# Attention over 128 sequences: the softmax shift split by two reductions, the denominators guarded in the evacuation, and the reciprocals broadcast one slot later

## Chip, cores and metric

The kernel runs on one core of one Trainium2 chip. The metric is the device time of one execution in microseconds (us), the median over several runs; lower is better. Engines are named as in the profile: PE is TensorE, DVE VectorE, ACT ScalarE, POOL GpSimd, and SP is SyncE, which here only issues transfers (SPq is its queue). All DMAs of the kernel go through that one queue.

## What is computed

Cross-attention over 128 independent sequences of 128 tokens, 256 features, 16 heads of 16, in float32, then a residual and a normalisation of each row:

```python
Q = jax.nn.relu(queries @ Wq + bq)
K = jax.nn.relu(keys @ Wk + bk)
V = jax.nn.relu(values @ Wv + bv)
...
key_masks = jnp.sign(jnp.abs(jnp.sum(K, axis=-1)))
scores = jnp.einsum('hbqd,hbkd->hbqk', Q_, K_) / d ** 0.5
scores = jnp.where(key_masks[None, :, None, :] == 0.0, NEG, scores)
scores = jnp.where(tril[None, None] == 0.0, NEG, scores)
attn = jax.nn.softmax(scores, axis=-1)
out = jnp.einsum('hbqk,hbkd->hbqd', attn, V_)
out = jax.nn.relu(out @ Wo + bo)
out = queries + out
return (out - mean) / (std + EPS)
```

`mean` and `std` (with n - 1) are those of each row of 256; `queries` is x, `keys` and `values` are ctx.

## The kernel before, in words

The work is a software pipeline written by hand. Time is cut into 152 slots; in slot n each engine does the stages of several sequences at once: the projection of unit n, the scores of sequence n - 7 (`LB`), the transposed scores and exponentials of n - 9 (`LC`), the output projection and residual of n - 16 (`LW`). Four sequences make a group g, and r = n mod 4 is the slot's place in a group; some steps are done once a group, at one r. `run_slots` (L117) writes slots 0 to 23 out, loops over slots 24 to 119 eight at a time, and writes the rest out. The order on each engine is the order of the statements in its own `slot` function, and engines meet only through semaphores: an instruction that waits holds everything behind it on its engine.

Around the change these stages matter.

- **Splitting Q and K into three bf16 parts.** ACT writes `proj`; DVE casts the first part (`first_part`, L710), POOL subtracts (`rest_of`, L908), DVE casts the second part (`second_part`, L716), POOL subtracts again (`third_of`, L916). Once a group POOL also splits the inputs, cT in slot r=1 (L896) and xT in slot r=3 (L892). SP copies the parts into the stacks `stack_q` (six copies, slot r=0) and `stack_k` (six, slot r=1), L357.
- **The softmax shift.** PE makes the scores of one sequence in four chunks (L482, L485); DVE takes the negated row maximum of each (`row_max`, L723), then splits the 16 maxima of each row into two bf16 parts (`shift_of`: a cast L731, a subtraction L733). In the next slot PE transposes them (L519), DVE copies them to SBUF (`shift_rows`, L740), SP copies them into two rows of `stack_q` (L370), and in the slot after that PE's transposed scores (`scores_t`, L496) contain the shift.
- **Denominators.** PE's weighted sum (L510) has, beside each head's 16 values, 16 rows that hold the sum of the exponentials. ACT evacuates it to `o_raw` (L653). Once a group SP gathers the denominators into `den` (L387, slot r=1); DVE guards them against zero (L784) and takes reciprocals (L787), both in slot r=2. SP copies the numerators to `o_all` (L394, four copies), writes the reciprocals to DRAM (L397), waits until they are there, and broadcasts them back into `recip_all` (L403, four copies), all in slot r=2. POOL multiplies (`scale_out`, L925) from slot r=3 on; ACT and DVE split the result (`o_hi` L645, `o_lo` L792 in `out_rest`), PE projects it (`project_out`, L540, L543), and DVE adds the residual and takes statistics (`residual`, L757, L761, L763).
- **Normalisation.** Once a group: DVE's variance (L768, slot r=0), POOL's square root (L934, slot r=0), DVE's `scales` (L773, L776, L778, slot r=1), ACT's normalisation (L678), SP's store (L409, slot r=3).

## Time and profile before

| | us |
|---|---|
| median of 3 runs | 1080.2 |
| lowest, highest | 1075.8, 1081.57 |
| the profiled execution, its own time | 1077.25 |
| its span in the trace | 1075.4 |
| PE busy | 925.0 (86%) |
| DVE busy | 855.3 (80%) |
| ACT busy | 669.5 (62%) |
| POOL busy | 589.3 (55%) |

The profile is one execution. Busy time is the time in which an engine had an instruction under way; what an engine waits for between two instructions is inferred from the semaphores. A matmul's row is longer than the distance to the next one, since they are pipelined, so distances between starts tell more. A row of the timeline gives the start, the duration, and in brackets the idle time before it with what ended it. Where an instruction is held up after it has been started, that time is part of its duration and not of an idle time.

### The profile page before, as it was taken

The numbers are of one execution on the slowest core, as the hardware profiler recorded it, in microseconds if no ns is written. First come the engines' busy times: TensorE is split into PE (matmuls) and PEld (weight loads), VectorE is DVE, ScalarE is ACT, GpSimd is POOL, SyncE is SP. The second block draws the span as 40 slices with busy tenths as digits, with TensorE's granted clock in tenths as the row PEclk, the third lists the DMA queues.
The fourth block names the chain that finished last, engine by engine and source line by source line (L and its number), as shares of the span: only waits on it lengthen the run. The fifth ranks groups of instructions, "written<-read, shape, count | busy, mean of one in ns | idle before, by whom it ended". The sixth has DMA issues, their size and how long they took to land.

```text
span 1075.4 us, 34965 instructions
## 1 busy us (share of the span) xinstructions
PE 925.0 (86%) x12162; PEld 761.6 (71%) x12162; DVE 855.3 (80%) x1932; ACT 669.5 (62%) x1157; POOL 589.3 (55%) x496
## 2 busy tenths in 40 slices
PE   2489998889989999899999999998999999998852
PEld 1367777778777777787777777877777778776742
DVE  4256687898888888888888899898888899886742
ACT  2247566667666667676666676766666767665642
POOL 5555565656565656555656565556555656563111
PEclk9799999999999999999999999999999999999885
DMA  7876676777878777878787777788867777867352
GB/s 134 168 206 194 187 195 186 184 211 207 232 204 220 195 211 201 205 200 228 207 213 206 207 204 213 189 230 211 223 183 205 196 213 209 224 188 190 89 103 79
DMA packets 149600, 208.31 MB, mean 194 GB/s; under 512 B 33774, under 2 KB 67629, under 8 KB 149550
## 3 DMA queue, kind: packets, MB, share of 16 engines
q1 hardware_dynamic: 149550, 207.64, 72.8%
q8 instruction: 31, 0.51, 0.2%
q14 instruction: 19, 0.16, 0.0%
HBM read 68.19 MB, written 17.83 MB: 80 GB/s over the span
## 4 chain that ended last, share of the span: by engine, by line
PE 25%; SPq 20%; DMA 20%; DVE 18%; issue 13%; POOL 3%; DVEq 1%; ACT 0%; POOLq 0%; ACTq 0%
DMA recip_dram<-recip 11%; SPq L394 9%; DMA stack_q<-shift 8%; DVE neg_max L723 7%; SPq L403 7%; PE qk_bank L447 6%; PE st_bank L496 4%; PE s_bank L482 4%; PE pv_bank L510 3%; DVE std_eps L773 2%; PE misc_bank L543 2%; SPq L357 2%; DVE z L757 2%; DVE stats L761 2%; POOL rest L908 2%
## 5 line engine op out<-in xcount | busy, mean ns | idle before, releaser
L639 ACT ACTIVATE probs<-st_bank,key_bias 128x512 f32<-128x512 f32 x512 | 323.9, 684 | 278.5 <-PE st_bank L499 277.1
L723 DVE TENSOR_REDUCE neg_max<-s_bank 128x4 f32<-128x512 f32 x512 | 336.2, 677 | 90.2 <-PE s_bank L485 89.6
L496 PE MATMUL st_bank<-stack_q,stack_k 128*128 128x128 bf16 x2048 | 179.6, 223 | 79.1 <-DMA stack_q<-shift 79.1
L496 PEld LDWEIGHTS st_bank<-stack_q,stack_k 128*128 128x128 bf16 x2048 | 131.1, 99 | 124.6 <-issue 63.6
L482 PE MATMUL s_bank<-stack_k,stack_q 126*128 126x128 bf16 x2048 | 179.5, 221 | 4.2 <-DMA stack_k<-k_part 2.9
L510 PE MATMUL pv_bank<-probs,v_aug 128*32 128x128 f32 x4096 | 170.3, 283 | 0.7 <-DVE z L757 0.4
L908 POOL TENSOR_TENSOR rest<-proj,q_part 128x512 f32<-128x512 f32 x64 | 74.5, 1164 | 162.7 <-DVE q_part L710 162.7
L925 POOL TENSOR_TENSOR o_all<-o_all,recip_all 128x256 f32<-128x256 f32 x128 | 94.6, 742 | 108.3 <-DMA recip_all<-recip_dram 108.3
L482 PEld LDWEIGHTS s_bank<-stack_k,stack_q 126*128 126x128 bf16 x2048 | 144.7, 99 | 6.8 <-issue 5.3
L908 POOL TENSOR_TENSOR rest<-proj,k_part 128x512 f32<-128x512 f32 x64 | 74.5, 1164 | 103.2 <-DVE k_part L710 103.2
L485 PE MATMUL s_bank<-tail_qk,id_bf 128*128 128x152 bf16 x512 | 120.0, 234 | 0.0
L499 PE MATMUL st_bank<-tail_kq,id_bf 128*128 128x152 bf16 x512 | 119.0, 232 | 0.0
L510 PEld LDWEIGHTS pv_bank<-probs,v_aug 128*32 128x32 f32 x4096 | 100.2, 111 | 16.0 <-issue 0.9
L669 ACT ACTIVATE proj<-qk_bank,bias_qk 128x512 f32<-128x512 f32 x128 | 88.4, 691 | 34.1 <-PE qk_bank L447 34.1
L916 POOL TENSOR_TENSOR q_part<-rest,q_part 128x512 bf16<-128x512 f32 x64 | 80.7, 1261 | 39.8 <-DVE q_part L716 39.8
L916 POOL TENSOR_TENSOR k_part<-rest,k_part 128x512 bf16<-128x512 f32 x64 | 80.6, 1260 | 37.9 <-DVE k_part L716 37.9
L678 ACT ACTIVATE z<-z,neg_mean_rstd,rstd 128x256 f32<-128x256 f32 x128 | 76.1, 598 | 32.3 <-DVE neg_mean_rstd L778 32.1
L653 ACT ACTIVATE o_raw<-pv_bank 128x512 f32<-128x512 f32 x128 | 76.7, 599 | 28.8 <-PE pv_bank L510 25.3
L543 PE MATMUL misc_bank<-w_hi,o_hi 128*128 128x256 f32 x256 | 84.8, 331 | 0.0
L892 POOL TENSOR_TENSOR xT_lo<-xT_raw,xT_hi 128x1024 fp32r<-128x1024 f32 x32 | 76.0, 2374 | 13.2 <-ACT xT_hi L617 7.2
L447 PE MATMUL qk_bank<-xT_hi,w_hi 128*128 128x512 f32 x128 | 60.0, 468 | 27.0 <-POOL xT_lo L892 26.2
L461 PE MATMUL v_bank<-w_hi,cT_hi 128*128 128x256 f32 x256 | 82.7, 323 | 0.0
(89 smaller groups left out, 2135.6 us busy)
## 6 DMA issues: line engine op xcount, KB each, us to landing
stack_q<-q_part SPq DMA_DIRECT2D x192, 256.0 KB, 4.5
stack_k<-k_part SPq DMA_DIRECT2D x192, 256.0 KB, 4.3
xT_raw<-xT SPq DMA_DIRECT2D x32, 512.0 KB, 4.3
cT_raw<-cT SPq DMA_DIRECT2D x32, 512.0 KB, 4.0
x_rows<-x SPq DMA_DIRECT2D x32, 512.0 KB, 3.6
o_all<-o_raw SPq DMA_DIRECT2D x128, 128.0 KB, 4.0
recip_all<-recip_dram SPq DMA_DIRECT2D x128, 128.0 KB, 2.6
out<-z SPq DMA_DIRECT2D x32, 512.0 KB, 3.2
```

Of the source, the lines that this page charges most:

```text
L394: sp.dma_start(o_all[g % 2][P // 2 * (a % 2):P // 2 * (a % 2 + 1), a // 2, :], o_raw[g % 2][2 * D * a:2 * D * a + D, :, :]).then_inc(num_i ...
L447: mm = pe.matmul(qk_bank[:], (w_hi, w_lo)[b][tensor][:, k, t * P:(t + 1) * P], src[a][:, k, :], start=(j == 0), stop=(j == 5))
L482: pe.matmul(s_bank[c % 2][:, (h % CH) * P:(h % CH + 1) * P], stack_q[g % 2][0:SHIFT_ROW, h, tok(b)], stack_k[g % 2][0:SHIFT_ROW, h, tok(b) ...
L485: pe.matmul(tail(s_bank[c % 2]), id_bf[:], tail_qk[:].unsqueeze(1).to_broadcast([P, CH, NT]), start=False, stop=True).then_inc(s_ready, 1)
L496: pe.matmul(st_bank[c % 2][:, (h % CH) * P:(h % CH + 1) * P], stack_k[g % 2][:, h, tok(b)], stack_q[g % 2][:, h, tok(b)], start=(h % CH == ...
L499: pe.matmul(tail(st_bank[c % 2]), id_bf[:], tail_kq[:].unsqueeze(1).to_broadcast([P, CH, NT]), start=False, stop=True).then_inc(st_ready, 1)
L510: mm = pe.matmul(pv_bank[2 * D * j:2 * D * (j + 1), c * P:(c + 1) * P], v_aug[:, b % RING, CH * c + j, :], probs[:, c, j * P:(j + 1) * P], ...
L543: mm = pe.matmul(dst, (o_hi, o_lo)[a][b % 2][:, k, :], (w_hi, w_lo)[m][3][:, k, :], start=False, stop=(j == 5))
L639: act.activation(probs[:, c, :], st_bank[c % 2][:], ACT.Exp, bias=key_bias[:, b % RING:b % RING + 1], scale=D ** -0.5).then_inc(exp_done, 1)
L723: dve.tensor_reduce(neg_max[:, b % 2, CH * c:CH * c + CH], s_bank[c % 2][:].rearrange("p (h k) -> p h k", k=P), AX.X, ALU.max, negate=True ...
L908: pool.tensor_tensor(rest[u % 2][:], proj[u % 2][:], part(g, tensor, 0)[:, t, :], ALU.subtract).then_inc(rest_done, 1)
L916: pool.tensor_tensor(part(g, tensor, 2)[:, t, :], rest[u % 2][:], part(g, tensor, 1)[:, t, :], ALU.subtract).then_inc(part3_done, 1)
```

## The change

It has five parts.

1. `shift_of`: the two bf16 parts of the shift are made by two `tensor_reduce` instructions in place of a cast and a subtraction. The maxima are kept with their sign in `row_shift`, whose three rows of words hold the maxima, the first part and the second part, each part as the upper half of a word; both reductions negate.
2. The guard is gone from DVE (L784). ACT adds 1e-30 to the denominator rows as it evacuates them: `Identity` with a bias from `den_guard` in place of `Copy`. A small set-up on POOL and DVE makes `den_guard`.
3. In DVE's slot, `out_rest`, `variance` (slot r=0), `key_masks` and `scales` (slot r=1) stand between the wait for POOL's first subtraction and the second cast. POOL's square root stands behind both subtractions in slot r=0.
4. `reciprocals` moves from the middle of slot r=2 to the end of slot r=1.
5. SP writes the reciprocals to DRAM at the start of slot r=2, and waits for that and broadcasts them in slot r=3, behind the shift.

```diff
@@ buffers
-        neg_max = sb("neg_max", [P, 2, NH])
-        shift_parts = sb("shift_parts", [P, 2, 2, NH], BF16)
+        row_shift = sb("row_shift", [P, 2, 3, NH])
+        row_top = row_shift[:, :, 0, :]
+        shift_parts = row_shift[:].bitcast(BF16).rearrange("p b m (h e) -> p b m h e", e=2)[:, :, 1:3, :, 1]
...
-        den_ok = sb("den_ok", [P, 64])
+        den_rows = sb("den_rows", [P, CH])
+        den_guard = sb("den_guard", [P, 1])
@@ SP, slot
+                g = (n - 14) // G
+                if r == 2 and s.has(g, NG):
+                    wait(sp, recip_done, s.groups(g + 1), True)
+                    sp.dma_start(recip_dram[g % 2].rearrange("(p t) -> p t", p=P), recip[:]).then_inc(recip_out, 16)
                 g = n // G + 1
...
-                    wait(sp, den_ok_done, s.groups(g), True)
+                    wait(sp, recip_done, s.groups(g), True)
                     sp.dma_start(den[:], o_raw[g % 2][D:P:2 * D, :, :]).then_inc(den_in, 16)
...
-                    wait(sp, recip_done, s.groups(g + 1), True)
-                    sp.dma_start(recip_dram[g % 2].rearrange("(p t) -> p t", p=P), recip[:]).then_inc(recip_out, 16)
-
+
+                g = (n - 15) // G
+                if r == 3 and s.has(g, NG):
                     wait(sp, recip_out, s.at(16 * (g + 1), 32), True)
                     wait(sp, mult_done, s.seqs(G * (g - 1)), True)
                     for a in range(CH):
@@ ACT
                         act.activation(o_raw[g % 2][:, :, tok(b)], pv_bank[:].rearrange("p (c t) -> p c t", c=NC),
-                                       ACT.Copy).then_inc(o_evac, 1)
+                                       ACT.Identity, bias=den_guard[:]).then_inc(o_evac, 1)
@@ DVE, set-up
+            dve.wait_ge(pool_const, 7)
+            dve.tensor_reduce(den_guard[:], den_rows[:], AX.X, ALU.add).then_inc(guard_done, 1)
@@ DVE, row_max and shift_of
-                dve.tensor_reduce(neg_max[:, b % 2, CH * c:CH * c + CH],
+                dve.tensor_reduce(row_top[:, b % 2, CH * c:CH * c + CH],
                                   s_bank[c % 2][:].rearrange("p (h k) -> p h k", k=P),
-                                  AX.X, ALU.max, negate=True).then_inc(max_done, 1)
+                                  AX.X, ALU.max).then_inc(max_done, 1)
...
-                dve.tensor_copy(shift_parts[:, b % 2, 0, :], neg_max[:, b % 2, :]).then_inc(part_a_done, 1)
+                dve.tensor_reduce(shift_parts[:, b % 2, 0, :], row_shift[:, b % 2, 0, :].unsqueeze(2),
+                                  AX.X, ALU.max, negate=True).then_inc(part_a_done, 1)
                 wait(dve, part_a_done, s.seqs(b + 1))
-                dve.tensor_tensor(shift_parts[:, b % 2, 1, :], neg_max[:, b % 2, :], shift_parts[:, b % 2, 0, :],
-                                  ALU.subtract).then_inc(parts_done, 1)
...
+                    dve.tensor_reduce(shift_parts[:, b % 2, 1, :], row_shift[:, b % 2, 0:2, :].rearrange("p m h -> p h m"),
+                                      AX.X, ALU.add, negate=True).then_inc(parts_done, 1)
@@ DVE, reciprocals
-                dve.tensor_scalar(den_ok[:], den[:], 1e-30, None, ALU.max).then_inc(den_ok_done, 1)
-                wait(dve, den_ok_done, s.groups(g + 1))
                 wait(dve, recip_out, s.at(16 * g, 32))
-                dve.reciprocal(recip[:], den_ok[:]).then_inc(recip_done, 1)
+                dve.reciprocal(recip[:], den[:]).then_inc(recip_done, 1)
@@ DVE, slot
-                if r == 0 and s.has((n - 20) // G, NG):
-                    variance(s, (n - 20) // G)
...
                 if s.has(n - 1, NB):
-                    second_part(s)
+                    wait(dve, rest_done, s.seqs(n))
                 if s.has(n - LW, NB):
                     out_rest(s)
+                if r == 0 and s.has((n - 20) // G, NG):
+                    variance(s, (n - 20) // G)
...
-                if r == 2 and s.has((n - 14) // G, NG):
-                    reciprocals(s, (n - 14) // G)
+                if s.has(n - 1, NB):
+                    second_part(s)
...
                 if s.has(n - LW, NB):
                     residual(s)
+                if r == 1 and s.has((n - 13) // G, NG):
+                    reciprocals(s, (n - 13) // G)
@@ POOL, slot
+                if s.has(n - 1, NB):
+                    rest_of(s)
+                    third_of(s)
                 g = (n - 20) // G
                 if r == 0 and s.has(g, NG):
                     wait(pool, var_done, s.groups(g + 1))
...
-                if s.has(n - 1, NB):
-                    rest_of(s)
-                    third_of(s)
```

How the instructions stand now, at two places. First SP's queue in the loop, from the last stack copy of slot r=1 to the shift of the next slot r=0 (`shift` rows are the shift's copies into the stack). Before:

```order
L357 DMA stack_k<-k_part 16x8x1024 x6
L370 DMA stack_q<-shift 2x16x128
L374 DMA cT_raw<-cT 128x2x512
L394 DMA o_all<-o_raw 64x1x512 x4
L397 DMA recip_dram<-recip 128x64
L403 DMA recip_all<-recip_dram 64x1x512 x4
L370 DMA stack_q<-shift 2x16x128
L409 DMA out<-z 128x4x256
L370 DMA stack_q<-shift 2x16x128
```

and now:

```order
L359 DMA stack_k<-k_part 16x8x1024 x6
L367 DMA recip_dram<-recip 128x64
L376 DMA stack_q<-shift 2x16x128
L380 DMA cT_raw<-cT 128x2x512
L400 DMA o_all<-o_raw 64x1x512 x4
L376 DMA stack_q<-shift 2x16x128
L409 DMA recip_all<-recip_dram 64x1x512 x4
L415 DMA out<-z 128x4x256
L376 DMA stack_q<-shift 2x16x128
```

The write to DRAM moved ahead of slot r=2's shift, and the broadcasts moved behind slot r=3's shift.

Second DVE, from the end of slot r=1 into slot r=2. Before:

```order
L757 SCALAR_TENSOR_TENSOR z<-misc_bank,x_rows 128x256
L761 BN_STATS stats<-z 128x6
L763 BN_AGGR mean_var<-stats 128x2
L710 CAST q_part_1<-proj 128x512
L723 TENSOR_REDUCE neg_max<-s_bank 128x4
L740 COPY shift<-misc_bank 32x128
L723 TENSOR_REDUCE neg_max<-s_bank 128x4
L716 CAST q_part_1<-rest 128x512
L792 TENSOR_TENSOR o_lo<-o_all,o_hi 128x256
L784 TENSOR_SCALAR den_ok<-den 128x64
L787 RECIPROCAL recip<-den_ok 128x64
```

and now:

```order
L769 SCALAR_TENSOR_TENSOR z<-misc_bank,x_rows 128x256
L773 BN_STATS stats<-z 128x6
L775 BN_AGGR mean_var<-stats 128x2
L797 RECIPROCAL recip<-den 128x64
L721 CAST q_part_1<-proj 128x512
L733 TENSOR_REDUCE row_shift<-s_bank 128x4
L752 COPY shift<-misc_bank 32x128
L733 TENSOR_REDUCE row_shift<-s_bank 128x4
L802 TENSOR_TENSOR o_lo<-o_all,o_hi 128x256
L726 CAST q_part_1<-rest 128x512
```

The reciprocal moved ahead of the first cast of slot r=2, the guard is gone, and o_lo stands ahead of the second cast.

## Rows read from the trace of the kernel before

**Rows 1.** Stretches: length, busy us of PE, PEld, DVE, ACT, POOL, clock, DMA share, GB/s.

```profile
115.30:976.80 861.50, 791.36 (x10641) 655.02 (x10641) 751.35 (x1677) 578.91 (x1003) 508.33 (x419) 0.99 0.76 206
...
455.00:470.00 15.00, 14.85 (x190) 12.53 (x191) 11.56 (x25) 9.47 (x16) 9.63 (x9) 0.89 0.83 240
```

**Rows 2.** Waits of PE over the span: us in total, times, longest us.

```profile
PE st_bank L496 <- DMA stack_q<-shift: 79.1, 35, 5.4
...
PE misc_bank L519 <- DVE z L757: 8.4, 28, 0.4
```

**Rows 3.** Timeline of PE (start us, us, line, what, count, idle time before).

```profile
455.15 0.61 PE L496 MATMUL st_bank<-stack_q,stack_k 128*128 128x128 bf16 x4 [2.33 <-DMA stack_q<-shift]
...
515.08 0.28 PE L461 MATMUL v_bank<-w_hi,cT_lo 128*128 128x256 f32 x1
517.59 0.40 PE L496 MATMUL st_bank<-stack_q,stack_k 128*128 128x128 bf16 x4 [2.24 <-DMA stack_q<-shift]
...
522.80 0.28 PE L540 MATMUL misc_bank<-bias_parts,ones_bf 128*128 128x256 bf16 x1
```

**Rows 4.** Timeline of SP's queue, slots r=2 to r=1: issues of transfers.

```profile
505.95 3.15 SPq L394 DMA_DIRECT2D o_all<-o_raw  x4
509.26 1.05 SPq L397 DMA_DIRECT2D recip_dram<-recip  x1
512.79 2.44 SPq L403 DMA_DIRECT2D recip_all<-recip_dram  x4
515.40 0.69 SPq L370 DMA_DIRECT2D stack_q<-shift  x1
...
527.43 0.62 SPq L387 DMA_DIRECT2D den<-o_raw  x1
```

**Rows 5.** Timeline of DVE in the same group.

```profile
511.06 0.20 DVE L740 COPY shift<-misc_bank 32x128 bf16<-32x128 bf16 x1
...
514.08 1.89 DVE L731 CAST shift_parts<-neg_max 128x16 bf16<-128x16 f32 x1
```

**Rows 6.** Timeline of POOL in the same group.

```profile
513.56 2.38 POOL L892 TENSOR_TENSOR xT_lo<-xT_raw,xT_hi 128x1024 fp32r<-128x1024 f32 x1
517.40 1.00 POOL L925 TENSOR_TENSOR o_all<-o_all,recip_all 128x256 f32<-128x256 f32 x1 [1.46 <-DMA recip_all<-recip_dram]
```

**Rows 7.** Single lines of DVE: durations ns min/median/max, first and last start us.

```profile
L723 DVE TENSOR_REDUCE neg_max<-s_bank x512: 626/680/693, 58.8 to 1022.9; 128x4 f32<-128x512 f32 x171
...
L731 DVE CAST shift_parts<-neg_max x128: 174/175/1900, 63.7 to 1023.6; 128x16 bf16<-128x16 f32 x128
...
L778 DVE SCALAR_TENSOR_TENSOR neg_mean_rstd<-mean_var,rstd x32: 161/2000/2083, 157.6 to 1068.8; 128x4 f32<-128x4 f32 x32
...
L784 DVE TENSOR_SCALAR den_ok<-den x32: 175/1151/1156, 102.3 to 1043.2; 128x64 f32<-128x64 f32 x32
...
L787 DVE RECIPROCAL recip<-den_ok x32: 552/553/554, 102.5 to 1043.4; 128x64 f32<-128x64 f32 x32
```

**Rows 8.** Groups of instructions: busy us, mean ns; idle before, releaser.

```profile
L669 ACT ACTIVATE proj<-qk_bank,bias_qk 128x512 f32<-128x512 f32 x128 | 88.4, 691 | 34.1 <-PE qk_bank L447 34.1
...
L653 ACT ACTIVATE o_raw<-pv_bank 128x512 f32<-128x512 f32 x128 | 76.7, 599 | 28.8 <-PE pv_bank L510 25.3
...
L908 POOL TENSOR_TENSOR rest<-proj,k_part 128x512 f32<-128x512 f32 x64 | 74.5, 1164 | 103.2 <-DVE k_part L710 103.2
...
L792 DVE TENSOR_TENSOR o_lo<-o_all,o_hi 128x256 fp32r<-128x256 f32 x128 | 53.4, 417 | 11.8 <-ACT o_hi L645 11.8
```

**Rows 9.** Timeline of PE, slot 130.

```profile
992.04 0.61 PE L496 MATMUL st_bank<-stack_q,stack_k 128*128 128x128 bf16 x4 [4.03 <-DMA stack_q<-shift]
```

**Rows 10.** Transfers to stack_q (landing); den in the tail: SP's issue, DVE's guard.

```profile
DMA to landing us min/median/max: 3.1/4.5/7.5
...
1040.71 0.62 SPq L387 DMA_DIRECT2D den<-o_raw  x1
...
1043.20 0.20 DVE L784 TENSOR_SCALAR den_ok<-den 128x64 f32<-128x64 f32 x1 [0.34 <-DMA den<-o_raw]
```

More of the change, by code:

```diff
@@ L273, in build @@
         o_lo_done = sem("o_lo_done")
-        den_ok_done = sem("den_ok_done")
         recip_done = sem("recip_done")
@@ L282, in build @@
         scale_done = sem("scale_done")
+        guard_done = sem("guard_done")
         keyless_done = sem("keyless_done")
@@ L627, in _ @@
             act.wait_ge(bias_qk_in, 16)
+            act.wait_ge(guard_done, 1)
             act.wait_ge(w_lo_done, 4)
@@ L686, in _ @@
             dve.wait_ge(bias_in, 16)
+            dve.wait_ge(pool_const, 1)
             dve.tensor_copy(bias_parts1[:, 0, :], bias_row).then_inc(bias_step, 1)
@@ L714, in second_part @@
                 g, tensor, t = unit(u)
-                wait(dve, rest_done, s.seqs(u + 1))
                 dve.tensor_copy(part(g, tensor, 1)[:, t, :], rest[u % 2][:]).then_inc(part2_done, 1)
@@ L730, in shift_of @@
                 wait(dve, shiftT_ready, s.seqs(b - 1))
-                dve.tensor_copy(shift_parts[:, b % 2, 0, :], neg_max[:, b % 2, :]).then_inc(part_a_done, 1)
+                dve.tensor_reduce(shift_parts[:, b % 2, 0, :], row_shift[:, b % 2, 0, :].unsqueeze(2),
+                                  AX.X, ALU.max, negate=True).then_inc(part_a_done, 1)
                 wait(dve, part_a_done, s.seqs(b + 1))
-                dve.tensor_tensor(shift_parts[:, b % 2, 1, :], neg_max[:, b % 2, :], shift_parts[:, b % 2, 0, :],
-                                  ALU.subtract).then_inc(parts_done, 1)
+                with nc.allow_low_precision(reason="a sum of two numbers, rounded once when it is written"):
+                    dve.tensor_reduce(shift_parts[:, b % 2, 1, :], row_shift[:, b % 2, 0:2, :].rearrange("p m h -> p h m"),
+                                      AX.X, ALU.add, negate=True).then_inc(parts_done, 1)
             def shift_rows(s):
@@ L874, in _ @@
             pool.memset(id_bf[:], 0.0)
+            pool.memset(row_shift[:], 0.0)
+            pool.memset(den_rows[:], 1e-30)
             pool.memset(tail_kq[:], 0.0)
@@ L887, in _ @@
                                pattern=[[1, P]], channel_multiplier=-1).then_inc(pool_const, 1)
+            pool.affine_select(out=den_rows[:], in_=den_rows[:], compare_op=ALU.is_ge, fill=0.0, base=-D,
+                               pattern=[[-2 * D, CH]], channel_multiplier=1).then_inc(pool_const, 1)
+            pool.wait_ge(pool_const, 6)
+            pool.affine_select(out=den_rows[:], in_=den_rows[:], compare_op=ALU.is_ge, fill=0.0, base=2 * D - 1,
+                               pattern=[[2 * D, CH]], channel_multiplier=-1).then_inc(pool_const, 1)
             pool.wait_ge(w_lo_done, 4)
```

## Prediction

> **What bounds the kernel now.** I began with the busy shares in the table above: TensorE (PE) 86%, VectorE (DVE) 80%, no engine full. So the question is who is late for whom. The steady part comes next: in the 861.5 us from slot 16 to slot 128 (28 groups of four slots, 30.8 us each) PE is busy 791.4 us and idle 70.1, DVE is busy 751.4 and GpSimd (POOL) 508.3 [rows 1]. PE thus works 28.3 us of each group and idles 2.5. Nearly all of PE's idle time has two names [rows 2]: the transfer of the softmax shift into stack_q, 35 waits and 79.1 us, and the residual z of DVE, 28 waits and 8.4 us, 0.3 each.
>
> One group shows the mechanism. PE starts the last matmul of slot r=3 at 515.08, so it could go on at about 515.2, and begins slot r=0 at 517.59 after 2.24 us for the shift [rows 3]. DVE had copied that shift to SBUF by 511.26, but its transfer was issued only at 515.40 [rows 4, 5]. In between SyncE's queue stood in slot r=2's work: four o_all copies to 509.1, the write of the reciprocals to DRAM at 509.26, the wait until it had landed, and four broadcasts from 512.79 to 515.23 [rows 4]. The reciprocals go out late because DVE makes them in the middle of slot r=2.
>
> A second effect lies beside it: small DVE instructions that last long while POOL runs. The 128x16 cast takes 0.175 us in the median and 1.90 at most; the one at 514.08 ends at 515.97, as POOL's xT_lo does (513.56 + 2.38 = 515.94) [rows 5, 6, 7]. The 128x4 instruction that makes neg_mean_rstd takes 2.00 us in the median against 0.16 at best, and the guard den_ok 1.15 against 0.18 [rows 7].
>
> **The change, part by part** (times of the group above, with PE's old wait taken out).
>
> *Broadcast one slot later.* The shift of slot r=3 now stands ahead of everything that waits for recip_dram. It can be issued at 511.3. How long it takes behind the four o_all copies no row shows. The old copy took 2.19 us from issue to PE's start, behind the broadcasts; stack_q transfers of 256 KB took 3.1 to 7.5, median 4.5 [rows 10]. I take 2.2, the same 8 KB transfer with four 128 KB copies just before it: landed at 513.5, 1.7 us before PE asks. At 4.5 PE would wait 0.6, at 7.5 it would wait 3.6. The gain is the 79.1 us of waits, less the one at 992.04 (4.03), which follows six stack fills and no broadcast [rows 2, 9]. Of the 75.1 left I take 73, for the few short waits ahead of the first broadcast stay. That counts the late ones too (the longest is 5.4), where slots are short.
>
> *What is queued behind the moved issues.* The broadcasts are issued behind the shift, from about 512.3, and POOL had them 4.61 us after their first issue (512.79 to 517.40) [rows 4, 6]: 516.9. POOL is at xT_lo until about 516.3, 0.35 later than before, as o_lo now stands ahead of the second cast. Scaling ends by 517.9 (0.73 to 1.00), POOL's subtraction `rest` (1.16) by 519.1, then DVE's o_lo (0.42) by 519.5 [rows 8]. PE asks for o_lo at 522.80 - 2.24 = 520.6 [rows 3]. So 1.0 us is left, and the cost is nothing; this is the thinnest cover of the change. Before, the broadcast landed for a slot that had itself slipped by 2.24; that cushion is gone. The recip_dram write (issue 1.05 us) now stands ahead of slot r=2's shift in the queue. It is released at the end of DVE's slot r=1; the shift copy follows on DVE after a cast and a reduction (0.68 [rows 7]), so the issue hides beside these. Output and input transfers behind them keep their order.
>
> *Reciprocals at the end of slot r=1.* DVE now waits there for den. Behind it are the first cast and the row maxima of slot r=2, for which PE waits. Den is issued at 527.43 behind six stack fills [rows 4], and DVE comes to it at about 532.1. In the quiet tail it landed 2.49 us after its issue (1040.71 to 1043.20); the fills took up to 7.5 [rows 10]. At 2.5 or 4.5 it costs nothing (529.9, 531.9), at 7.5 DVE stands 2.8 us, of which about 2 are cushion, since PE needs the first row maximum of slot r=2 only in its second half. I take 4.5, as den is queued like a fill: no cost. The reciprocal itself took 552 to 554 ns in all 32 cases, so it is not held up by POOL [rows 7].
>
> *Guard moved into the evacuation.* It removes up to 1.15 us per group from DVE [rows 7]. ScalarE pays: 128x512 out of PSUM takes 691 ns with a bias from memory and 599 without [rows 8], 0.09 x 128 = 12 us. ScalarE is busy 578.9 of the 861.5 us [rows 1], and PE reads pv_bank again half a slot later: nothing on the path.
>
> *Shift by two reductions.* 128 casts and 128 subtractions become 256 reductions of 16 outputs from SBUF. No row has such a one: bounds are 0.17 us, what the cast takes undisturbed, and 0.68, what a reduction of 512 elements takes [rows 7]. I take 0.17 to 0.2, as 16 or 32 elements are near the cast. Whether POOL can hold them up is bounded by 0 and the cast's 1.72 us. The 512 reductions of row maxima ran beside POOL all the time and never took over 693 ns [rows 7], but they read PSUM; I take 0. The Trainium skill, SBUF — State Buffer, section "Who interferes with whom", says that a cast or a tensor_scalar can take the port pair that VectorE shares with GpSimd, and that tensor_reduce on trn2 never does. By that rule too the 1.72 us go. The same section speaks against the change as well: whichever starts first keeps the pair for its whole instruction, so a lock is not removed but met by the next cast. In rows: DVE now reaches the first cast of slot r=0 at about 515.6, with xT_lo running to 516.3, and is held for 0.7; PE needs that slot's first row maximum only for the third chunk of scores, half a slot later, so this costs nothing.
>
> *Scale factors and variance between POOL's two halves of a split.* POOL is idle there, as its second half waits for DVE's second cast. So the 1.84 us of neg_mean_rstd go, and the second cast is later by 0.4 to 0.8. With this, DVE's 26.8 us per group fall by some 5.5 us against a period of 28: time that is worth only what PE waits for, the 8.4 us for z [rows 2]. I take 7.
>
> *Clock.* The mean granted clock of the stretch is 0.99, and in the 15 us from 455, with a shift wait at their start, 0.89 [rows 1]: 1.65 us at the full level lost in that one, part of it at 1.2 instead of 2.4 GHz. PE had idled 2.33 us just before [rows 3]. 861.5 x 0.01 = 8.6 us (4 to 13, as 0.99 is rounded); without the waits most should go. I take 5.
>
> Sum: 73 + 7 + 5 = 85 us. The profiled execution has 1077.25, which gives 992.3; the median of the runs shown is 1080.2, 3 us more. I set the forecast between the two: **994 us**. If every term comes whole (75 + 8.4 + 8.6), it is 985. A measurement of this kernel can tell about 0.5%, 5 us, from no change.
>
> **The rivals.**
> 1. *A late feed takes part of it back.* Either the broadcast is late for POOL, and through scale, rest and o_lo PE waits in slot r=0, or den is late for DVE. For it: covers of 1.0 and some 2 us, and a queue that is now busy 76% of the time [rows 1] and will be some 84%. Against it: in steady state no wait for o_lo is among PE's costly ones. At 1.0 us per group this gives back 28 us: 1022.
> 2. *The two reductions are still held up by POOL.* Slot r=3's z and the first cast of r=0 stay 1.7 us late. PE has room for most of it; the z waits stay. Some 8 us given back: 1002.
> 3. *Slower: the shift lands late.* Today the round trip to DRAM empties the queue ahead of the broadcasts. Now the shift goes out 2.2 us behind o_all's last issue, with cT_raw's 512 KB ahead too. PE must have it 3.9 us after its issue; from 3.9 + 2.24 + 0.3 = 6.4 us on the group is slower than before. At the 7.5 us that a fill took, it loses 3.6 for 2.5: 28 x 1.1 = 31 us, 1108. Against it: the shifts of slots r=1 go out right behind 1.5 MB of fills and PE hardly waits for them before slot 128.
> 4. *It does not do what it says.* The wait for recip_dram in slot r=3 still holds the queue because the write was late. The write has a whole slot (7 us) and took 3.5 (509.26 to 512.79): I see no ground. 1077.
>
> **Chances.** The forecast 0.66 (its own range 984 to 1004), rival 1 0.20, rival 2 0.07, rival 3 0.04, rival 4 0.03. The range of 984 to 1024 takes in the forecast, rival 2 and most of rival 1. Faster by over 0.5%: 0.93; within it 0.02; slower 0.05.
>
> **What would show it.** Right: no line "st_bank <- stack_q<-shift" of over 1 us in slots r=0, that transfer issued within 0.5 us of the shift copy; the group at 27.8 to 28.3 us; PE over 97% busy between slots 16 and 128, clock 1.00; both reductions under 0.25 us also beside xT_lo; neg_mean_rstd at 0.16. Wrong: PE waits for o_lo or for the shift in slot r=0, DVE idle ahead of the reciprocal with den as releaser, or casts of 1 to 2 us in the first part of slots r=0 and r=2, in which the lock is met again.

## The result and the profile after

The changed kernel takes 982.36 us (median of 4, 981.83 to 984.43), beside 1080.87 for the kernel before in the same session: a ratio of 0.910, 95% interval 0.907 to 0.913. The profiled execution has 981.83 us of its own and a span of 980.1, 95.3 less than before. That is faster than the forecast of 994, and 1.6 us below the low end of its range of 984 to 1024.

Page, busy time and share of each engine, of the changed kernel:

```profile
PE 909.8 (93%) x12162; PEld 754.1 (77%) x12162; DVE 716.8 (73%) x1901; ACT 677.2 (69%) x1157; POOL 577.3 (59%) x500
```

Same matmuls, and two things moved on PE: its idle time went from 150.4 to 70.3 us (-80.1), and its busy time from 925.0 to 909.8 (-15.2). DVE lost 138.5 us.

Slots 16 to 128 of the changed kernel (columns as in [rows 1]):

```profile
109.40:890.70 781.30, 778.24 (x10643) 648.96 (x10641) 616.61 (x1647) 585.38 (x1003) 495.52 (x419) 1.00 0.85 228
```

The 28 groups take 781.3 us, 27.9 each, where they took 861.5 [rows 1]: 80.2 less, 67.1 of it idle time and 13.1 busy time of PE. PE is now busy 99.6% of the stretch: it is the bound. The other 15 us lie outside it: 6 before slot 16 and 9 behind slot 128. The 6 are hardly the change's: slot 16 began at 109.4 us here, at 115.6 before, and between 112 and 119 in the profiled runs of the experiments; in e2 below it began at 115.8, and the median was the same as the changed kernel's.

Waits of PE over the span (us in total, times, longest us), beside [rows 2]:

```profile
PE misc_bank L546 <- DVE o_lo L802: 14.7, 7, 5.6
PE st_bank L502 <- DMA stack_q<-shift: 7.3, 8, 2.0
```

The shift waits went from 79.1 to 7.3 us, and the 28 waits for z ahead of the transpose, 8.4 us, are gone. The o_lo waits are those of the last slots, where slots are short; the kernel before had the same seven (15.7 us). Outside these rows the waits for POOL's xT_lo in the first slots fell from 26.2 to 22.2 us, and two new waits for ACT's o_raw, 4.7 us, stand in the last slots. e2 below, with the broadcasts back in slot r=2, does not have these two; its shift waits in the last slots are 6.8 us, where they are 3.1 here.

One group, as in [rows 4 to 6]. SP's queue in slots r=2 to r=0:

```profile
600.69 0.48 SPq L367 DMA_DIRECT2D recip_dram<-recip  x1
...
603.03 3.59 SPq L400 DMA_DIRECT2D o_all<-o_raw  x4
608.38 0.69 SPq L376 DMA_DIRECT2D stack_q<-shift  x1
609.24 2.44 SPq L409 DMA_DIRECT2D recip_all<-recip_dram  x4
```

DVE:

```profile
608.10 0.20 DVE L752 COPY shift<-misc_bank 32x128 bf16<-32x128 bf16 x1
...
612.18 0.17 DVE L741 TENSOR_REDUCE row_shift<-row_shift 128x16 bf16<-128x16 f32 x1
612.39 0.19 DVE L745 TENSOR_REDUCE row_shift<-row_shift 128x16 bf16<-128x32 f32 x1
...
614.15 0.61 DVE L721 CAST k_part<-proj 128x512 bf16<-128x512 f32 x1 [0.33 <-issue]
...
616.27 0.43 DVE L802 TENSOR_TENSOR o_lo<-o_all,o_hi 128x256 fp32r<-128x256 f32 x1 [0.19 <-POOL rest L927]
```

POOL:

```profile
610.77 2.39 POOL L911 TENSOR_TENSOR xT_lo<-xT_raw,xT_hi 128x1024 fp32r<-128x1024 f32 x1
613.75 0.73 POOL L944 TENSOR_TENSOR o_all<-o_all,recip_all 128x256 f32<-128x256 f32 x1 [0.59 <-DMA recip_all<-recip_dram]
614.99 1.17 POOL L927 TENSOR_TENSOR rest<-proj,k_part 128x512 f32<-128x512 f32 x1 [0.51 <-DVE k_part L721]
```

PE:

```profile
613.29 0.40 PE L502 MATMUL st_bank<-stack_q,stack_k 128*128 128x128 bf16 x4
...
618.50 0.28 PE L546 MATMUL misc_bank<-bias_parts,ones_bf 128*128 128x256 bf16 x1
```

The shift is issued 0.28 us after its copy begins, and PE starts slot r=0 at 613.29 without a wait. The broadcasts follow it directly, since the reciprocals had gone to DRAM at 600.69, and POOL has them 4.51 us after their first issue (forecast 4.61). Both reductions lie inside xT_lo and take 0.17 and 0.19 us. o_lo ends at 616.7 and PE uses it at 618.50. I call this distance the cover of o_lo: 1.8 us here, 2.0 in the median of the slots r=0 and never under 1.6, against 1.0 forecast.

Single lines (minimum/median/maximum ns), beside [rows 7]:

```profile
L741 DVE TENSOR_REDUCE row_shift<-row_shift x128: 173/174/179, 60.8 to 930.8; 128x16 bf16<-128x16 f32 x128
...
L790 DVE SCALAR_TENSOR_TENSOR neg_mean_rstd<-mean_var,rstd x32: 161/164/164, 150.8 to 973.5; 128x4 f32<-128x4 f32 x32
```

**Intervals between slots.** Where waits are short their rows are a poor measure, so I used the starts of each slot's first `tail_kq` matmul of PE. An interval r=1 runs from the start of slot r=0 to that of slot r=1, so it holds slot r=0's work, and so on; the sum is over its 28 intervals from slot 16 to slot 128, behind it the median of one, in us. The last columns are of experiments told below.

| interval r | before | after | queue alone (e1) | queue + early reciprocals (e10) | changed, old places (e6) | fill (e5) |
|---|---|---|---|---|---|---|
| 0 | 259.5 / 9.27 | 194.6 / 6.88 | 193.9 / 6.88 | 192.6 / 6.88 | 192.6 / 6.88 | 260.5 / 9.19 |
| 1 | 201.0 / 6.88 | 192.6 / 6.88 | 215.4 / 7.72 | 193.0 / 6.88 | 192.6 / 6.88 | 193.9 / 6.88 |
| 2 | 197.7 / 7.06 | 198.1 / 7.06 | 202.6 / 7.09 | 199.6 / 7.06 | 198.0 / 7.06 | 197.8 / 7.06 |
| 3 | 203.2 / 7.21 | 196.0 / 6.88 | 216.4 / 7.87 | 215.5 / 7.62 | 204.1 / 7.21 | 203.0 / 7.22 |

From before to after, r=0 loses 65.0 us (the shift waits), r=3 7.2 (the z waits), and r=1 8.4: six of its 28 intervals took 8.1 to 8.4 us instead of 6.88, each right after a shift wait. The changed kernel has one such interval itself, an r=0 of 8.4 us behind a gap of PE of 1.8 us that ended at 132.17. The granted clock in its 8 us is 0.79:

```profile
132.00:140.00 8.00, 7.83 (x89) 6.06 (x90) 3.93 (x11) 5.05 (x8) 4.74 (x4) 0.79 0.32 92
```

### The profile page after: what moved, and what is told of

It reads as the page before. It is cut to its first block, busy times and chain, and to the rows that moved or that the text cites. A ratio compares the mean times of both kernels' runs of the same rounds, so it can differ in the third digit from the quotient of the medians.

```text
span 980.1 us, 34940 instructions
## 1 busy us (share of the span) xinstructions
PE 909.8 (93%) x12162; PEld 754.1 (77%) x12162; DVE 716.8 (73%) x1901; ACT 677.2 (69%) x1157; POOL 577.3 (59%) x500
## 3 DMA queue, kind: packets, MB, share of 16 engines
q1 hardware_dynamic: 149550, 207.64, 79.8%
## 4 chain that ended last, share of the span: by engine, by line
PE 78%; DMA 8%; SPq 6%; issue 3%; DVE 2%; POOL 1%; ACT 1%; POOLq 0%; ACTq 0%; DVEq 0%
PE qk_bank L453 19%; PE pv_bank L516 11%; PE st_bank L502 11%; PE s_bank L488 10%; PE misc_bank L549 8%; PE v_bank L467 8%; DMA stack_q<-shift 4%; SPq L359 4%; PE s_bank L491 3%; PE st_bank L505 3%; PE misc_bank L546 2%; PE misc_bank L525 2%; DMA den<-o_raw 2%; PE v_bank L464 1%; DMA recip_all<-recip_dram 1%
## 5 line engine op out<-in xcount | busy, mean ns | idle before, releaser
L733 DVE TENSOR_REDUCE row_shift<-s_bank 128x4 f32<-128x512 f32 x512 | 338.2, 682 | 128.7 <-PE s_bank L491 125.5
L502 PE MATMUL st_bank<-stack_q,stack_k 128*128 128x128 bf16 x2048 | 176.6, 221 | 7.8 <-DMA stack_q<-shift 7.3
L488 PE MATMUL s_bank<-stack_k,stack_q 126*128 126x128 bf16 x2048 | 175.7, 219 | 4.9 <-DMA stack_k<-k_part 4.6
L516 PE MATMUL pv_bank<-probs,v_aug 128*32 128x128 f32 x4096 | 167.7, 279 | 5.6 <-ACT o_raw L660 4.7
L502 PEld LDWEIGHTS st_bank<-stack_q,stack_k 128*128 128x128 bf16 x2048 | 128.8, 98 | 50.5 <-issue 32.6
L935 POOL TENSOR_TENSOR q_part<-rest,q_part 128x512 bf16<-128x512 f32 x64 | 74.2, 1159 | 81.1 <-DVE q_part L726 81.1
L935 POOL TENSOR_TENSOR k_part<-rest,k_part 128x512 bf16<-128x512 f32 x64 | 74.4, 1162 | 66.0 <-DVE k_part L726 66.0
L660 ACT ACTIVATE o_raw<-pv_bank,den_guard 128x512 f32<-128x512 f32 x128 | 88.1, 689 | 9.0 <-PE pv_bank L516 3.8
L453 PE MATMUL qk_bank<-xT_hi,w_hi 128*128 128x512 f32 x128 | 58.9, 460 | 23.1 <-POOL xT_lo L911 22.2
```

The costliest lines, as they stand in the source:

```text
L453: mm = pe.matmul(qk_bank[:], (w_hi, w_lo)[b][tensor][:, k, t * P:(t + 1) * P], src[a][:, k, :], start=(j == 0), stop=(j == 5))
L488: pe.matmul(s_bank[c % 2][:, (h % CH) * P:(h % CH + 1) * P], stack_q[g % 2][0:SHIFT_ROW, h, tok(b)], stack_k[g % 2][0:SHIFT_ROW, h, tok(b) ...
L502: pe.matmul(st_bank[c % 2][:, (h % CH) * P:(h % CH + 1) * P], stack_k[g % 2][:, h, tok(b)], stack_q[g % 2][:, h, tok(b)], start=(h % CH == ...
L516: mm = pe.matmul(pv_bank[2 * D * j:2 * D * (j + 1), c * P:(c + 1) * P], v_aug[:, b % RING, CH * c + j, :], probs[:, c, j * P:(j + 1) * P], ...
L733: dve.tensor_reduce(row_top[:, b % 2, CH * c:CH * c + CH], s_bank[c % 2][:].rearrange("p (h k) -> p h k", k=P), AX.X, ALU.max).then_inc(ma ...
L935: pool.tensor_tensor(part(g, tensor, 2)[:, t, :], rest[u % 2][:], part(g, tensor, 1)[:, t, :], ALU.subtract).then_inc(part3_done, 1)
```

## The experiments

All were timed in three rounds beside the kernel before, whose median was between 1078.2 and 1081.6 us in these sessions. I write R for the reductions, P for the new places on DVE and POOL (variance, scale factors, second cast, root), E for the early reciprocals and their early write, G for the guard in the evacuation, Q for the queue move.

**What is the wait worth beside its own length, through the clock?** e5 leaves the kernel before as it is and fills part of the wait with matmuls whose result is overwritten.

```diff
+                if c == 0 and s.n % G == 0 and s.n >= 16:
+                    wait(pe, exp_done, s.chunks(NC * b - 1))
+                    for j in range(9):
+                        pe.matmul(st_bank[0][:].rearrange("p (h t) -> p h t", h=CH), id_bf[:],
+                                  id_bf[:].unsqueeze(1).to_broadcast([P, CH, P]), start=True, stop=True)
                 if c == 0:
                     wait(pe, shift_in[b % 2], s.at(16 * (b // 2 + 1), 16 * RING // 2))
```

> The kernel before, with nine matmuls whose result is thrown away ahead of PE's wait for the shift in each slot r=0 from slot 16 on. It measures the term for the clock alone. Theory A (the slow slots after a wait come from PE idling in it): the period of a group stays about 30.4 us, but the slots r=1 of 8.1 to 8.4 us and matmul rows of 0.6 us for four disappear; granted clock of the stretch 1.00; total 8 to 13 us less, 1068 to 1073. Theory B (the slow slots have another cause): as many slow slots as before, 1076 to 1084.

1070.6 us (1068.11 to 1072.58), ratio 0.990 [0.983, 0.997], as theory A has it. Slots 16 to 128:

```profile
118.80:974.00 855.20, 838.25 (x10895) 671.87 (x10893) 752.55 (x1677) 577.87 (x1003) 508.12 (x419) 1.00 0.77 207
```

The clock of the stretch is 1.00 where it was 0.99 [rows 1], intervals r=1 fall from 201.0 to 193.9 with one slow one left, and intervals r=0 stay at 9.2. So the slow ones came from PE's idling: the gaps ahead of the six were 2.1 to 2.3 us, and 3.2 once. Most gaps of that length had no slow interval behind them; about one group in five had. (A stretch at the lower of the two levels, 1.2 GHz, costs some 1.4 us.) Together the slow intervals are worth 7 to 8 us. Between the profiled executions the stretch is 6.3 us shorter; of the 10.9 us between the medians it shows no more.

**Queue alone, and everything without it.** e1 is the kernel before with Q:

```diff
                     sp.dma_start(recip_dram[g % 2].rearrange("(p t) -> p t", p=P), recip[:]).then_inc(recip_out, 16)

+                g = (n - 15) // G
+                if r == 3 and s.has(g, NG):
                     wait(sp, recip_out, s.at(16 * (g + 1), 32), True)
```

> The kernel before with one edit: the wait for recip_dram and the four broadcasts stand in slot r=3 behind the shift; reciprocals and the write to DRAM stay in slot r=2. Theory A (the round trip ahead of the shift is what PE waited for, and the slow-clock stretches follow from these waits): waits of PE for the shift fall from 79 us to under 12, the z waits stay or grow a little, total 988 to 1000 us against 1081. Theory B (with PE no longer waiting, DVE, 26.8 us of work and stalls per group, becomes the bound): shift waits gone but new waits for z, row maxima or o_lo, total 1005 to 1030.

e3 is the changed kernel with reciprocals, write, wait and broadcasts all in slot r=2 again (R, P and G remain):

```diff
-                g = (n - 14) // G
-                if r == 2 and s.has(g, NG):
-                    wait(sp, recip_done, s.groups(g + 1), True)
-                    sp.dma_start(recip_dram[g % 2].rearrange("(p t) -> p t", p=P), recip[:]).then_inc(recip_out, 16)
...
-                g = (n - 15) // G
-                if r == 3 and s.has(g, NG):
+                    wait(sp, recip_done, s.groups(g + 1), True)
+                    sp.dma_start(recip_dram[g % 2].rearrange("(p t) -> p t", p=P), recip[:]).then_inc(recip_out, 16)
                     wait(sp, recip_out, s.at(16 * (g + 1), 32), True)
...
-                if r == 1 and s.has((n - 13) // G, NG):
-                    reciprocals(s, (n - 13) // G)
...
+                if r == 2 and s.has((n - 14) // G, NG):
+                    reciprocals(s, (n - 14) // G)
```

> The changed kernel with reciprocals, write, wait and broadcasts all back in slot r=2 as before (the two reductions, the guard in the evacuation and the scale factors in POOL's pause stay). Theory A: z waits gone (8 us), shift waits stay at 60 to 80 us and the slow clock with them: 1062 to 1073 us against 1081. Theory B (DVE's stalls were what delayed the shift): under 1030.

e1 took 1040.55 us (1039.14 to 1041.53), ratio 0.963 [0.956, 0.969]; e3 1034.33 (1031.35 to 1037.87), ratio 0.957 [0.950, 0.964]. Both expectations missed, and both theories with them. Waits of e1:

```profile
ACT o_hi L647 <- POOL o_all L927: 54.0, 33, 10.4
...
PE misc_bank L542 <- DVE o_lo L794: 31.7, 32, 8.3
...
PE misc_bank L521 <- DVE z L759: 9.5, 28, 0.4
...
PE st_bank L498 <- DMA stack_q<-shift: 6.4, 11, 1.6
```

The queue move does what it says: the shift waits go (79.1 to 6.4), intervals r=0 are at 6.88. But intervals r=1 and r=3 grow by 14.4 and 13.2 us, and between slots 16 and 128 PE now waits 14.2 us for o_lo, where it waited for none before. I had expected it at 1030 us at most; it lacks 58 us to the changed kernel. In the other direction, e3's shift waits shrink and do not go:

```profile
PE st_bank L499 <- DMA stack_q<-shift: 50.5, 36, 5.6
```

At 562.0 and 591.2, the starts of two slots r=0, they are 1.2 and 1.4 us, not 2.24. The reason is in SP's queue. The start of slot r=2 on PE, first in the kernel before and then in e3, and e3's issue of the numerators:

```profile
504.80 0.40 PE L496 MATMUL st_bank<-stack_q,stack_k 128*128 128x128 bf16 x4
```

```profile
579.35 0.40 PE L499 MATMUL st_bank<-stack_q,stack_k 128*128 128x128 bf16 x4
...
579.42 3.57 SPq L396 DMA_DIRECT2D o_all<-o_raw  x4
```

The kernel before issued the numerators at 505.95 [rows 4], 1.15 us after PE began the slot, and e3 0.07 us after. The shift ahead of them is earlier by 0.9 us too, and it waits for DVE. So with R, P and G DVE runs ahead, the queue starts its work of slot r=2 about 1 us earlier, and PE waits about 1 us less. The slow intervals r=1 fall from six to two and the z waits go. Each of the two halves alone gives 40 to 47 us.

**Early reciprocals, or their place in the queue?** e2 is the changed kernel with the broadcasts back in slot r=2, ahead of the shift; the reciprocals stay early.

```diff
-                g = (n - 15) // G
-                if r == 3 and s.has(g, NG):
                     wait(sp, recip_out, s.at(16 * (g + 1), 32), True)
```

> The changed kernel with the broadcasts back in slot r=2, ahead of slot r=3's shift; reciprocals and the write stay early. Theory A (the landed write costs no wait any more, so the four broadcasts end at about 11.6 on the clock where the shift is copied at 11.3): equal to the changed kernel within 0.5%, 978 to 987 us, perhaps a little better in the last slots, where the late broadcast holds ScalarE. Theory B (the place of the broadcasts in the queue is what counts): shift waits of 2 us per group come back, 1040 or more.

982.49 us (980.87 to 984.43), ratio 0.909 [0.903, 0.915]: the changed kernel's time, as theory A has it. Its queue in one group:

```profile
603.50 0.54 SPq L367 DMA_DIRECT2D recip_dram<-recip  x1
...
605.82 3.29 SPq L400 DMA_DIRECT2D o_all<-o_raw  x4
609.26 3.36 SPq L407 DMA_DIRECT2D recip_all<-recip_dram  x4
612.73 0.69 SPq L376 DMA_DIRECT2D stack_q<-shift  x1
```

With the write landed long before, the broadcasts follow the numerators with no gap (before there was one of 2.5 us, [rows 4]), and the shift, although behind them, is in time. So moving the broadcasts and making the reciprocals early each remove the same wait, and with R, P, E and G in place Q is worth nothing. E alone on the kernel before was not run.

**Which part holds e1 back?** The other parts were put on top of Q, each alone and R and P together, and R, P and G were taken singly from the whole. e10 adds E, e8 adds P, e9 adds R, e13 adds G, e11 adds R and P.

```diff
@@ e10: E
-                if r == 2 and s.has((n - 14) // G, NG):
-                    reciprocals(s, (n - 14) // G)
...
+                if r == 1 and s.has((n - 13) // G, NG):
+                    reciprocals(s, (n - 13) // G)
...
@@ e9: R
-                dve.tensor_copy(shift_parts[:, b % 2, 0, :], neg_max[:, b % 2, :]).then_inc(part_a_done, 1)
+                dve.tensor_reduce(shift_parts[:, b % 2, 0, :], row_shift[:, b % 2, 0, :].unsqueeze(2),
+                                  AX.X, ALU.max, negate=True).then_inc(part_a_done, 1)
...
@@ e13: G
-                dve.tensor_scalar(den_ok[:], den[:], 1e-30, None, ALU.max).then_inc(den_ok_done, 1)
...
-                                       ACT.Copy).then_inc(o_evac, 1)
+                                       ACT.Identity, bias=den_guard[:]).then_inc(o_evac, 1)
```

> The kernel before with two parts of the change: broadcasts one slot later on SP's queue, and the reciprocals (with their guard on DVE) at the end of slot r=1 with their write at the head of slot r=2; DVE's split, maxima and scale factors as before. Runs so far: the queue move alone 1040.6, all parts 982.4; the reductions are worth 15 in either surrounding, the moved places 12. Theory A (the parts add, and early reciprocals are worth the remaining 31: no guard held by POOL ahead of the row maxima of slot r=2, no o_lo wait of PE): 1003 to 1015 us. Theory B (early reciprocals give nothing while the other stalls stand): 1030 to 1042.

> The kernel before with two parts of the change: broadcasts one slot later, and the second part's cast, the variance, the scale factors and POOL's root in their new places; reciprocals late and guarded on DVE. Theory A (additive): 1024 to 1034 us, with the z waits of PE gone and the o_lo waits left. Theory B (POOL's root ahead of the rest is what makes o_lo late, so that this part alone takes both waits): 1003 to 1018.

> The kernel before with two parts of the change: broadcasts one slot later on SP's queue, and the shift split by two reductions. The queue move alone gave 1040.6 us with DVE busy 110 of 120 us. Theory A (DVE is the bound there, every us of DVE counts: 32 casts of about 1.9 us shrink to 0.17 us, so up to 50 us): 990 to 1015 us. Theory B (the queue move's shortfall is in the maxima and in den_ok, not in the cast): 1030 to 1042.

> The kernel before with two parts of the change: broadcasts one slot later, and the denominators guarded in ScalarE's evacuation, so that DVE's tensor_scalar is gone; the reciprocal stays in slot r=2, in its old place ahead of the last two row maxima. With the queue move alone (1040.6 us) the guard took 1.03 us on average, held by POOL, and the reciprocal 0.55 us. Theory A (the 33 us that early reciprocals gave on the queue move came from this held guard in front of the row maxima of slot r=2): 1006 to 1022 us. Theory B (they came from the reciprocal and its write being early): 1032 to 1042.

> The changed kernel's queue move, reductions and new places, with the reciprocals late (slot r=2, after a guard on DVE, their write behind the shift's queue of that slot). Theory A (additive: early reciprocals are worth 31 of the 98): 1009 to 1019 us. Theory B (the root's place is what makes o_lo late, and early reciprocals are then worth little): 983 to 996.

From the changed kernel, e4 takes R back (cast and subtraction again), e6 P, e7 G:

> The changed kernel with the shift split by a cast and a subtraction again, everything else as changed. The cast stands where POOL's 2.4 us xT_lo split runs in slot r=3, so both theories expect about 1.9 us for it there instead of 0.17. Theory A (DVE's stalls cost only once DVE has no slack left; at 73% busy one stall of 1.7 us a group is absorbed): 982 to 988 us. Theory B (each stall of DVE in the order of the work costs its share of the 58 us that the two single parts lack against the whole): 992 to 1015, with PE short of work in slots r=3 and r=0.

> The changed kernel with the second part's cast, the variance, the scale factors and POOL's root in the places they had before, everything else as changed. Both theories expect the scale factors' operations to be held by POOL again (over 1 us for the longest of them). Theory A (absorbed by DVE's slack): 982 to 988 us. Theory B (each stall counts): 992 to 1015, with the z waits back in slots r=3 or longer slots r=1.

> The changed kernel with the denominators guarded by DVE's tensor_scalar ahead of the reciprocal again, and a plain copy in the evacuation; reciprocals stay one slot early. Theory A (absorbed): 981 to 985 us. Theory B: the guard is held by POOL's cT_lo split, reciprocals are late for the write of slot r=2: 985 to 1000.

| kernel | has | us (lowest to highest) | ratio [95%] |
|---|---|---|---|
| e1 | Q | 1040.55 (1039.14–1041.53) | 0.963 [0.956, 0.969] |
| e13 | Q G | 1035.2 (1028.35–1038.36) | 0.958 [0.953, 0.962] |
| e8 | Q P | 1025.85 (1023.97–1030.83) | 0.947 [0.943, 0.951] |
| e9 | Q R | 1025.41 (1023.61–1031.85) | 0.950 [0.944, 0.956] |
| e10 | Q E | 1007.12 (1004.79–1008.56) | 0.930 [0.926, 0.934] |
| e11 | Q R P | 1002.01 (994.17–1006.24) | 0.927 [0.923, 0.931] |
| e4 | Q P E G | 996.65 (995.88–998.7) | 0.924 [0.919, 0.930] |
| e6 | Q R E G | 993.92 (991.31–994.56) | 0.920 [0.915, 0.926] |
| e7 | Q R P E | 980.52 (978.01–982.99) | 0.909 [0.903, 0.915] |
| changed | all | 982.36 (981.83–984.43) | 0.910 [0.907, 0.913] |

On top of Q, R gives 15 alone and 14 last, P 15 alone and 12 last, E 33 alone and 20 last (1002.0 - 982.4), the guard 5 alone and nothing last (the intervals overlap both times). The first contributions, 15 + 15 + 33 = 63, come near the 60 from e1 to e7. The last ones, 14 + 12 + 20 = 46, do not, and R and P together give 38.5 (e1 to e11) where their single gains add to 30: each is worth more with the other in place.

Against the expectations: e10 came as its theory A has it and e13 as its theory B, so the held guard is not what E cures. e4 and e6 lie inside theory B, each at its low end; but in e4 PE's waits stand in slots r=2, and not in r=3 and r=0. e7 came 0.5 us under its theory A. e9 (1025) and e11 (1002) lie between their theories. e8 (1026) is inside theory A by its number only. That theory had the o_lo waits left; they went, as theory B said of them, and shift waits came in their place:

```profile
PE st_bank L498 <- DMA stack_q<-shift: 27.6, 27, 4.2
...
PE misc_bank L542 <- DVE o_lo L793: 16.8, 6, 8.5
```

They stand at the start of slots r=2 and r=3 (13 and 9 of them over 0.2 us). What delays those shifts stays open.

**What E and P do for o_lo.** e13, one group. SP's queue:

```profile
582.94 1.55 SPq L398 DMA_DIRECT2D recip_dram<-recip  x1
584.60 0.71 SPq L371 DMA_DIRECT2D stack_q<-shift  x1
586.74 2.45 SPq L406 DMA_DIRECT2D recip_all<-recip_dram  x4
```

POOL:

```profile
591.41 0.74 POOL L937 TENSOR_TENSOR o_all<-o_all,recip_all 128x256 f32<-128x256 f32 x1 [2.38 <-DMA recip_all<-recip_dram]
592.11 1.01 POOL L946 TENSOR_TENSOR std<-var_n,half 128x4 f32<-128x4 f32 x1
593.08 1.16 POOL L920 TENSOR_TENSOR rest<-proj,k_part 128x512 f32<-128x512 f32 x1
```

DVE, and PE behind it:

```profile
594.27 0.43 DVE L724 CAST k_part<-rest 128x512 bf16<-128x512 f32 x1 [1.65 <-POOL rest L920]
594.62 0.42 DVE L798 TENSOR_TENSOR o_lo<-o_all,o_hi 128x256 fp32r<-128x256 f32 x1
```

```profile
595.09 0.28 PE L543 MATMUL misc_bank<-bias_parts,ones_bf 128*128 128x256 bf16 x1 [0.41 <-DVE o_lo L798]
```

The write, issued late, holds the queue for 1.4 us after the shift (585.3 to 586.7); POOL idles 2.38 us for the broadcast, does its root and only then `rest`; DVE stands 1.65 us, and o_lo and the last two row maxima of slot r=0 are late. This is rival 1's chain, and as P is missing here it is longer by the root (1.01). With E the broadcasts go out 0.15 us behind the shift (e10, 597.50 + 0.70 to 598.35), and intervals r=1 are back at 6.88.

E is not the only part that breaks this chain. PE's waits for o_lo between slots 16 and 128 are 14 to 16 us in e1, e9 and e13, the kernels with Q and neither E nor P, and none in any kernel with one of them. The cover of o_lo in slots r=0 is 0.2 us in the median with E alone (e10), 0.8 with P alone (e8), 1.6 with R and P (e11) and 2.0 with all. The trace of e11 has these rows, its slots 16 to 128 and its waits for o_lo over the span:

```profile
114.70:896.90 782.20, 777.77 (x10644) 647.70 (x10641) 623.07 (x1675) 576.16 (x1003) 494.56 (x419) 1.00 0.86 227
```

```profile
PE misc_bank L543 <- DVE o_lo L796: 15.2, 7, 6.7
```

So in this execution, without E, the stretch is 0.9 us longer than that of the changed kernel (6.2 longer than that of e7), and the seven o_lo waits are again those of the last slots. It took 994.2 us, the fastest of e11's four; of its 12.3 us over the changed kernel's trace 5.3 lie ahead of slot 16 and 6.1 behind slot 128. The part behind slot 128 takes 89.3 to 91.0 us in all six kernels with E and 93.3 to 98.4 in all that lack it, so 4 to 6 us of E's worth lie there. Why the median of e11 is 8 us above its trace stays open.

**Why R is worth 14 to 15.** The cast of e1 and that of e4, single lines:

```profile
L733 DVE CAST shift_parts<-neg_max x128: 174/176/1907, 66.9 to 988.3; 128x16 bf16<-128x16 f32 x128
```

```profile
L741 DVE CAST shift_parts<-row_shift x128: 174/740/2222, 65.1 to 944.4; 128x16 bf16<-128x16 f32 x128
```

In the changed kernel's order of work the old cast is held up in more than half of the slots (e4, median 740 ns, where it was 176), as it falls on POOL's other subtractions too. The reductions in the same place never exceeded 179 and 194 ns. This agrees with the rule of the Trainium skill, SBUF — State Buffer, "Who interferes with whom", that tensor_reduce on trn2 never contends. The same section says of the two-port modes, which a cast can enter, that whichever engine issues first has the shared ports for its whole instruction and the other blocks. The changed kernel's first casts agree with that: the one at 614.15 in the group above began beside POOL's multiplication (613.75 to 614.48), took 0.61 us, where the median is 0.43, and ended 0.28 us after POOL, as the other long ones did. Between slots 16 and 128, 18 of 112 first casts took over 0.6 us and none over 0.93.

For PE the held cast of e4 means 4.4 us of z waits and 4.0 of shift waits between slots 16 and 128 in e4, where the changed kernel has none and 2.6. Of the 14.1 us between the two traces 7.8 lie there and 5.6 ahead of slot 16, so how the held cast comes to cost all of its 14 us is not shown.

**Why P is worth 12 to 15.** In e6 neg_mean_rstd is held again (median 2001 ns, row below), the z waits are back (8.1 us, 27 times), and intervals r=3 stand at 7.21 instead of 6.88, 8 us in the sum. Its cover of o_lo in slots r=0 is 0.8 us, where all parts give 2.0; no wait came of that here.

```profile
L790 DVE SCALAR_TENSOR_TENSOR neg_mean_rstd<-mean_var,rstd x32: 161/2001/2077, 153.2 to 986.2; 128x4 f32<-128x4 f32 x32
```

## Why the prediction was right and wrong

- **Broadcast later, shift in time: right.** 75 us of waits forecast to go, 73 taken; 71.8 went. The shift was issued at once, landed in time, and POOL's distance to the broadcast was 4.5 us.
- **"The reciprocals go out late because DVE makes them in the middle of slot r=2": misread.** In that group they were made by 507.45, and the queue reached their write only at 509.26, behind the four o_all copies [rows 4]. In every group from the fourth on they were done 1.1 us or more before the write, and the write followed the copies within 0.2 us. Its place held it back, and the change moves that too; DVE's part of E is what allows the earlier place.

```profile
506.90 0.55 DVE L787 RECIPROCAL recip<-den_ok 128x64 f32<-128x64 f32 x1
```

- **Idle time in all: right in size.** The waits for the shift and for z fell by 79.8 us, where 73 + 7 = 80 was forecast. That PE's whole idle time fell by 80.1 is in part luck: the first slots had some 5 us less of waits, for which the change gives no reason, and the new waits for o_raw took 4.7.
- **Clock: the term that failed, by its size.** "I take 5"; PE's busy time fell by 15.2 us, 13.1 between slots 16 and 128. 8.4 us are the six slow intervals r=1, and e5 showed that filling the wait takes 7 of them away. A further part is not the clock. In intervals r=0 PE waits 2.24 us by the row, but the intervals lost 2.39 in the median. The last matmul ahead of the wait has a row of 0.28 us, while the next one usually starts 0.12 after it. The 0.16 us between count as busy, 28 x 0.16 = 4.5 us. I had priced the wait by its row. That these two parts add to 12.9 of the 13.1 is partly chance: the changed kernel's own slow interval takes 1.5 back, and intervals r=3 lost some 2 more than the rows of the z waits say. The 10.2 us by which busy time fell more than the 5 are all that the sum of 85 lacks to the 95.3 us between the two profiled spans. With 13 instead of 5 the sum is 93 and the forecast, placed by the same step, 986; 2 more us of busy time lie outside the 28 groups.
- **DVE's time "worth only what PE waits for, the 8.4 us for z; I take 7": wrong as an attribution.** It is not true of the kernel before: e3 has R, P and G without the queue move and without E, and is 47 us faster, since the late shift itself hung in part on a late DVE. Nor is it true once the shift wait is gone, and with it the 2.24 us of room that it gave every late DVE instruction: e1 gives back 14.4 us in intervals r=1 and 13.2 in r=3. R and P together are worth 27 us (e10 to e7) to 39 (e1 to e11). The sum did not show it since the term of 73 already assumed that nothing takes the wait's place, which only R, P and E bring about. That the sum has the right idle time although this term is wrong is so far luck. DVE's busy time fell by 4.8 us a group, forecast 5.5.
- **Early reciprocals "no cost": right, and half the matter.** Between slots 16 and 128 DVE waited for den four times, 0.6 us at most. But I gave them no worth either, while without them the changed order is 20 us slower by the medians (e11); the trace of e11 shows 6 of these behind slot 128.
- **Guard at nothing: right** (e7), and ScalarE's price too: 689 ns a time, 0.09 more, off the path.
- **Reductions at 0.17 to 0.2 us, not held: right.** Rival 2 did not come, nor did first casts of 1 to 2 us in the 28 groups.
- **Cover of o_lo, 1.0 us: right in kind**, measured 2.0 in the median. It hangs on P more than on E: 0.8 without P (e6), 1.6 without E (e11). Rival 1 came in none of these, but in e1, e9 and e13.
- Rivals 3 and 4 did not come. The "queue busy 76% of the time" is the mean busy share of the 16 DMA engines; it rose to 0.85.

## What to carry to other kernels

A wait that recurs in each period hides other things that are late by less than it, and it may itself be as long as it is because of them: here DVE's late instructions cost 8.4 us by the table of waits, and mending them was worth 47 by itself (e3). Before pricing its removal, shorten the period on paper and look again at every cover. Price a wait of PE by the distance between starts, not by its row: here 2.39 for 2.24, and every fifth one cost 1.4 us more in slow matmuls behind it. And when a round trip through DRAM stands in a queue, try to start it earlier before moving what is behind it: with the other parts in place, e2 got the whole gain without moving the broadcasts.

## What the runs showed of the hardware

- Gaps of PE of 2.1 to 2.3 us already brought the granted clock down for a time, in about one group of five (0.89 over 15 us, [rows 1]), and one of 1.8 us did in the changed kernel; nine small matmuls in the gap removed all but one of the slow intervals.
- How often a small DVE instruction is held by POOL depends on where the order puts it: the same 128x16 cast has a median of 176 ns in e1 and of 740 in e4, and the 128x64 guard 1152 in e1, 524 in e7 and 186 in e11. The 128x64 reciprocal right behind the guard was not held in any of them (553 ns).
